# Order of VectorE's work in the even steps of a state-space stage: overlap product ahead of the softplus start

### What does this kernel compute?

```python
zxbcdt = x @ in_w.T
z, xBC, dt = ...                       # split into 256, 512 and 4 columns
xBC = silu(causal_conv4(xBC) + conv_b)
xs, Bm, Cm = ...                       # split into 256, 128 and 128 columns
dt = softplus(dt + dt_bias)
A = -exp(A_log)
y = ssd(xh * dt[..., None], A * dt, Bh, Ch, CHUNK)   # decays exp(segsum(A*dt)), weighted C.B overlaps
y = y + D * xh
y = rmsnorm(y * silu(z), norm_w)
return y @ out_w.T
```

### What was edited?

In `StateSpace.dve` the calls for `prep` (overlap and weights) move among those of the softplus: the overlap product comes first, then the softplus start, then the weights, then the first four terms of the series. Only VectorE's order changes; no operation is added or removed.

```diff
             soft = self.softplus(n) if n % PAIR == 0 and 2 <= n < UNITS else None
+            if there(prep):
+                self.overlap_dve(dve, prep)
             if soft:
                 soft.start_dve(dve, n)
+            if there(prep):
+                self.weights_dve(dve, prep)
+            if soft:
                 soft.series_dve(dve, n, 0, 4)
-            if there(prep):
-                self.overlap_dve(dve, prep)
-                self.weights_dve(dve, prep)
             if there(conv):
                 self.tap_dve(dve, conv, 0)
```

### What did one profiled run look like?

One profiled execution on the slowest core, in us unless ns is written; L12 is line 12 of the kernel. 1 busy time (PEld: TensorE's weight loads), 2 busy tenths in 40 slices (PEclk: granted clock), 3 DMA queues, 4 the chain that ended last, 5 costly groups with the idle time before them and its releaser, 6 DMA issues.

```text
span 2330.6 us, 37840 instructions
## 1 busy us (share of the span) xinstructions
PE 1902.6 (82%) x13360; PEld 1272.4 (55%) x13360; DVE 1630.6 (70%) x3706; ACT 1302.9 (56%) x2688; POOL 629.0 (27%) x599
## 2 busy tenths in 40 slices
PE   6999774987999999948874388899898997679796
PEld 4666562445777777523452255555565676434465
DVE  6778776775777777558759947888888457468443
ACT  4666542675878787616755236676665312247532
POOL 2112002202544444332005523334333001121043
PEclk9999985998999999969997689999999898779897
DMA  4000003421000000035101000000000100254112
GB/s 189 1 1 1 1 1 89 136 66 37 1 1 1 1 1 1 1 87 149 55 2 74 0 1 1 1 1 1 1 1 1 53 3 1 109 149 125 44 33 77
DMA packets 80011, 87.39 MB, mean 37 GB/s; under 512 B 6562, under 2 KB 70099, under 8 KB 78801
## 3 DMA queue, kind: packets, MB, share of 16 engines
q1 hardware_dynamic: 78481, 82.49, 11.3%
q0 software_dynamic: 1344, 2.49, 0.4%
HBM read 54.39 MB, written 30.70 MB: 37 GB/s over the span
## 4 chain that ended last, share of the span: by engine, by line
PE 43%; DVE 30%; issue 11%; ACT 8%; POOL 4%; DMA 2%; SPq 0%; another core or an unknown queue 0%; DVEq 0%; ACTq 0%; POOLq 0%
PE bank L469 37%; DVE scratch L1226 3%; DVE scratch L3047 2%; DVE scratch L3067 2%; ACT XN L1998 2%; PE bank L653 2%; PE bank L368 1%; POOL w_early L3243 1%; DVE w_keep L1894 1%; POOL w_early L3238 1%; DVE stats L245 1%; PE bank L693 1%; DVE scratch L721 1%; DVE w_keep L1897 1%; DVE w_early L2499 1%
## 5 line engine op out<-in xcount | busy, mean ns | idle before, releaser
L469 PE MATMUL bank<-scratch 64*128 64x256 bf16 (+7 forms) x3056 | 335.0, 306 | 68.6 <-DMA scratch<-parts 39.9
L1226 DVE TENSOR_REDUCE scratch<-bank 128x2 f32<-128x512 f32 x384 | 245.7, 686 | 98.2 <-PE bank L469 95.5
L469 PEld LDWEIGHTS bank<-scratch 64*128 64x128 bf16 (+4 forms) x3056 | 187.2, 122 | 190.4 <-DVE scratch L1226 65.1
L469 PE MATMUL bank<-w_keep,scratch 128*128 128x128 f32 (+4 forms) x1760 | 248.9, 333 | 42.7 <-ACT scratch L806 20.8
L1312 ACT ACTIVATE w_keep<-bank 128x512 f32<-128x512 f32 x384 | 210.8, 596 | 70.4 <-PE bank L469 64.7
L469 PEld LDWEIGHTS bank<-w_keep,scratch 128*128 128x128 f32 (+3 forms) x1760 | 185.8, 186 | 111.0 <-issue 62.5
L469 PE MATMUL bank<-XNT,w_keep 128*128 128x256 f32 (+4 forms) x800 | 236.9, 435 | 4.9 <-POOL w_keep L2133 2.7
L469 PE MATMUL bank<-w_early,scratch 64*128 64x256 f32 (+3 forms) x1152 | 168.5, 355 | 40.8 <-ACT w_early L3152 25.6
L469 PEld LDWEIGHTS bank<-XNT,w_keep 128*128 128x128 f32 x800 | 149.1, 196 | 57.8 <-issue 30.3
L469 PEld LDWEIGHTS bank<-w_early,scratch 64*128 64x128 f32 (+3 forms) x1152 | 122.0, 188 | 89.7 <-issue 34.6
L806 ACT ACTIVATE scratch<-bank,scratch 128x256 f32<-128x256 f32 x256 | 100.5, 475 | 76.9 <-DVE scratch L721 76.9
(11 more groups left out here) (453 smaller groups left out, 3971.2 us busy)
## 6 DMA issues: line engine op xcount, KB each, us to landing
scratch<-parts SPq DMA_DIRECT2D x24, 1024.0 KB, 5.1
parts<-scratch SPq DMA_DIRECT2D x192, 96.0 KB, 2.4
parts<-scratch SPq DMA_DIRECT2D x96, 64.0 KB, 2.1
w_early<-pack_l3f SPq DMA_DIRECT2D x1, 5206.0 KB, 17.2
w_keep<-pack_l2f SPq DMA_DIRECT2D x1, 2124.0 KB, 12.5
w_early<-pack_mamba SPq DMA_DIRECT2D x1, 2120.0 KB, 18.9
w_keep<-pack_l2x SPq DMA_DIRECT2D x1, 2049.0 KB, 7.8
w_keep<-taps SPq DMA_DIRECT2D x4, 512.0 KB, 5.4
```

The lines of the kernel that those rows point to most:

```text
L469: return pe.matmul(out, lhsT, rhs, start=start, stop=stop, skip_group_check=True)
L1226: dve.tensor_reduce(neg[:, :, h], self.k.bank[5 - g % 2][:, :].rearrange("p (t s) -> p t s", s=S), AXX, ALU.max, negate=True).then_inc(*s. ...
```

### How fast was the old version?

| | |
|---|---|
| median of three runs | 2331.0 us (2326.49 to 2332.38) |
| profiled execution | 2332.38 us, span 2330.6 us, mean granted TensorE clock 0.906 of full speed |
| busy share of the span | PE 82%, DVE 70%, ACT 56%, POOL 27% |
| 550 to 978 us (the state-space stage, 428 us) | PE 406.5 us busy, ACT 335.0, DVE 313.6, POOL 184.4; granted clock 0.99 |
| chain of waits from 700 to 800 us, by line | PE L469 40.0%, issue 12.8%, DVE L1894 8.4%, ACT L1998 7.9%, DVE L1897 5.3%, DVE L1612 4.3% |
| start of TensorE's uninterrupted work in that chain | 713.12, 738.81, 764.50 and 790.19 us, each behind DVE L1940 |

### Did it help?

Slower: a run takes 0.79% more time than it did.

| | before | changed |
|---|---|---|
| median | 2330.9 us | 2347.9 us (2345.68 to 2352.2) |
| ratio | | 1.0079, 95% interval 1.0058 to 1.0098 |
| two-step cycle of the state-space stage | 25.69 us | 26.96 us |
| first to last overlap product (L1906) | 395.7 us | 412.5 us |

The kernel is 17 us slower (by the interval, 14 to 23 us), and the profiles put the loss in the stage: the time from its first to its last overlap product grew by 16.8 us.

What follows compares the result with a forecast made beforehand. The prediction took VectorE's even-step work, on a two-step chain without slack, as the bound: +1.86 - 0.1 - 1.4 + 0.95 = +1.3 us per even step, times 15 is +20 us, giving 2350 us, range 2337 to 2362.

Steps and rivals of the forecast that it cites:

- The path: Even steps of the state-space stage: the two-step cycle is one chain without slack, so VectorE's loss before the late-decays product lengthens the end.
- What the early overlap brings: Overlap product in each even step: no longer delayed by the small softplus operations, it starts earlier, taking off 0.1 us.
- The small operations' price: Nine small softplus operations moved behind the overlap product in each even step: 1.86 us added ahead of the first tap.
- The taps set free: First tap's two operations in each even step: starting later, they escape GpSimd's multiplication, giving back up to 1.4 us.
- The hold on the small operations: Moved small operations in each even step: they now meet GpSimd's multiplication and are held 0.7 to 1.4 us, 0.95 in the sum.
- The total: Whole kernel: +1.3 us for each of fifteen even steps, +20 us in all, giving 2350 us.
- The strongest way to the other side: Even steps: small operations unheld, taps free; +0.36 us a step, 5 us in all, 2336 us; within 0.3% had chance 0.12.

### Why was the prediction right in outcome, and where its terms were off?

The main cause of the 17 us is the wait that the new order leaves empty: in every even step VectorE has a wait of some 3.7 us for TensorE's overlap product, and ScalarE's exponent arrives in the middle of it. The old order used the second half of the wait for nine small softplus operations, and the overlap product followed them 0.13 us after TensorE's end. The new order leaves the wait empty and does them behind it, on the chain that sets the end; a cycle of two steps grew from 25.69 to 26.96 us. Moving back only the first five of the nine, so that four stay behind, took the loss from 17 to 8 us.

- **The path.** The prediction held that VectorE's even step lies on a chain without slack, so that its loss counts in full. So it was: the time between two long TensorE runs of the two-step cycle went from 25.69 to 26.96 us, and TensorE still starts the next run right behind VectorE's product with the late decays. One link is another than the prediction described: before, the chain came back to VectorE by way of ScalarE's exponent, and now it comes by TensorE's overlap alone, with the exponent there 1.79 us early (758.91 for 760.70 us).
- **What the early overlap brings.** 0.1 us was forecast, as VectorE had been only 0.13 us late for it; measured 0.09 us (start 0.04 us after TensorE's end).
- **The small operations' price** was put at 1.86 us, from the first one's start to the overlap's start before. This term was mis-sized. From the overlap's start to the first tap's start went 1.27 us before and 4.12 us after; less 1.28 us of hold that leaves +1.57 us. The missing 0.29 us is time between dependent operations, by the starts in the two traces: the softplus start begins 0.20 us after the overlap copy does, where the weights, which need the copy, began 0.32 us after it; and the weights run where the series would have waited for the start. With the weights moved ahead of the softplus start, the cycle was 0.24 us longer.
- **The taps set free.** The convolution's first tap, two operations behind the moved ones, ran beside GpSimd before. A gain of 1.4 us was forecast; they fell from 2.09 to 0.61 us, 1.48 us.
- **The hold on the small operations**, the time by which they last longer beside GpSimd, was forecast as 0.7 to 1.4 us, with 0.95 in the sum, and laid to GpSimd's multiplication alone. It was 1.28 us: 0.80 on the third operation beside the multiplication, and 0.47 on the fourth beside GpSimd's next operation, the sum of squares. The step that failed is that one: a second GpSimd operation follows the first without a gap, and takes its turn between two small ones. The trace of the kernel before had shown as much: the first tap's two operations took 1.36 us and then some 0.8 us, for about 0.35 each undisturbed, the second of them beside the sum of squares (759.19 to 759.96 us). This error and that of the small operations' price have opposite signs, and they cancel: +1.57 - 0.09 - 1.48 + 1.28 = +1.28 us, measured +1.27, forecast +1.3. That the sum came so close is luck, for two of its terms were off by 0.3 us each.
- **The total.** 15 even steps at 1.3 us gave 20 us and 2350 us; measured 2347.9, +17 us. The number of steps was too high: only 13 cycles run at the longer rhythm (608.04 to 958.57 us, before 610.33 to 944.35 us), which is 16.5 us, and the cycles at the stage's fill and its drain add only 0.3 us to the 16.8 us by which its overlap products spread further.
- **The strongest way to the other side**, small operations unheld beside GpSimd, did not happen. With all but a sixteenth of GpSimd's multiplication and sum of squares left out in both orders, the changed one took 2325.2 us and the old one 2315.3: the hold and the release nearly cancel, and removing both does not remove the loss. Nor is the loss the hold alone: in the order with only four small operations behind the wait, the hold was 1.54 us against 1.48 us before, and the cycle still grew by 0.67 us.

The rule that small operations are held too agrees with the Trainium skill, SBUF — State Buffer, section "Who interferes with whom": a VectorE instruction that has two inputs in SBUF, or runs in a two-port mode, and a GpSimd instruction that reads SBUF exclude each other, and the one that comes second blocks fully. The traces agree in each direction that one holds up the other. A 128x16 product of two SBUF tensors took 0.98 us beside GpSimd and 0.17 with most of GpSimd's work left out. GpSimd's own multiplication took 1.77 us when VectorE's half of the weights, an operation of 0.69 us, had started 0.04 us ahead of it, and 1.27 us when that came later; the 0.50 us between them is less than the 0.65 us that the weights still had to run, but GpSimd's times in a profile are rough.

### What carries over to other kernels?

Before an operation is moved ahead, ask what ends the wait in front of it: here the one moved ahead could gain 0.1 us, while the ones it passed had been nearly free, because they filled a wait. Small dependent operations that need something ready early belong in the wait for something that is ready late. With GpSimd beside VectorE, moving work did not avoid the hold in this kernel, it handed it to the next operations that GpSimd can hold; count the hold once, and look for the GpSimd operation behind the first. And count the steps that run at the steady rhythm, not those in the loop.

### What was not expected of the hardware?

The reciprocal, with one input in SBUF, was not held. It ran in 0.25 us beside GpSimd's multiplication in the changed kernel and beside its sum of squares in the order with the weights ahead of the softplus start, while the product right behind it took 0.98 us in the one and 0.36 us in the other, for 0.17 us undisturbed. The same section of the Trainium skill, SBUF — State Buffer, says that a VectorE instruction with at most one SBUF input, outside the two-port modes, does not contend with GpSimd; these rows agree, if the reciprocal runs outside those modes. A `tensor_scalar` of the same 128x16 shape, also with one input, was held in that second order (1.24 us for 0.17).
